# Looking up one more weight tile by gathers, with finer pacing, in a four-layer kernel on eight cores

**Profiler page.** One profiled execution on the slowest core, in us unless ns is written; L12 is line 12 of the kernel. 1 busy time (PEld: TensorE's weight loads), 2 busy tenths in 40 slices (PEclk: granted clock), 3 DMA queues, 4 the chain that ended last, 5 costly groups with the idle time before them and its releaser, 6 DMA issues.

```text
span 1652.0 us, 28176 instructions; the slowest of 8 cores (1575.4 to 1652.0 us)
## 1 busy us (share of the span) xinstructions
PE 1549.7 (94%) x10490; PEld 1414.0 (86%) x10490; DVE 1160.6 (70%) x2323; ACT 1065.5 (65%) x1695; POOL 865.8 (52%) x758
## 2 busy tenths in 40 slices
PE   6899999999899999999999999999997999999987
PEld 5788788888788999999989889899996899999975
DVE  4677667666777778777777778777787555656657
ACT  3544445454677767767767677767774677777765
POOL 2455556555566566666666666666612344445420
PEclk9999999999999999999999999999998899999998
DMA  5112221121322222222222222222230555445543
GB/s 142 34 42 73 73 69 40 29 67 29 90 54 55 67 55 55 67 55 54 67 54 54 65 56 55 65 56 55 65 93 1 166 168 164 154 153 164 156 153 110
DMA packets 101559, 133.23 MB, mean 81 GB/s; under 512 B 26576, under 2 KB 69584, under 8 KB 101424
## 3 DMA queue, kind: packets, MB, share of 16 engines
q1 hardware_dynamic: 79408, 128.58, 24.3%
q0 software_dynamic: 22016, 2.86, 4.9%
HBM read 130.77 MB, written 0.61 MB: 80 GB/s over the span
## 4 chain that ended last, share of the span: by engine, by line
PE 81%; DVE 9%; issue 4%; ACT 3%; another core or an unknown queue 2%; SPq 1%; DMA 0%; ACTq 0%; DVEq 0%
PE banks L1090 35%; PE banks L487 7%; PE banks L488 7%; PE banks L489 7%; PE bank L487 6%; PE bank L489 6%; PE bank L488 6%; DVE plain_b L1291 2%; PE banks L740 2%; ACT plain_a L813 1%; PE bank L1461 1%; PE banks L1461 1%; DVE banks L1273 1%; DVE rounded_b L1262 1%
## 5 line engine op out<-in xcount | busy, mean ns | idle before, releaser
L1047 POOL DMA_INDIRECT a_rows<-in_codebook_dram,codes_at x560 | 577.5, 1031 | 416.2 <-PE bank L489 143.9
L1090 PE MATMUL banks<-rounded_b 128*128 128x256 f32 x5504 | 697.3, 285 | 21.7 <-issue 9.5
L1090 PEld LDWEIGHTS banks<-rounded_b 128*128 128x128 f32 x5504 | 676.3, 191 | 36.8 <-issue 18.2
L1273 DVE COPY_PREDICATED banks<-plain_b,banks 128x512 f32<-128x512 int32 x344 | 238.5, 693 | 168.0 <-PE banks L1090 118.0
L1204 ACT ACTIVATE plain_b<-banks 128x512 f32<-128x512 f32 x344 | 205.3, 597 | 210.8 <-DVE banks L1273 118.0
L493 POOL TENSOR_TENSOR rounded_cl<-plain_cw,rounded_cw 128x1024 fp32r<-128x1024 f32 x64 | 153.2, 2395 | 229.6 <-ACT rounded_cw L1449 229.6
L1291 DVE COPY_PREDICATED plain_b<-plain_b 128x512 f32<-128x512 int32 (+4 forms) x435 | 248.2, 593 | 2.5 <-issue 0.8
L1194 ACT ACTIVATE rounded_b<-fp_b,one 128x1024 fp32r<-128x1024 f16 x172 | 197.1, 1146 | 0.1
L1186 ACT ACTIVATE fp_b<-fp_b,less_row 128x1024 f16<-128x1024 f16 x172 | 196.2, 1141 | 0.0
L1047 POOL DMA_INDIRECT early_b<-in_codebook_dram,codes_at x128 | 134.4, 1050 | 74.6 <-PE banks L1090 43.1
L1262 DVE TENSOR_SCALAR rounded_b<-fp_b,row_number 128x1024 fp32r<-128x1024 f16 x172 | 129.8, 754 | 1.4 <-PE bank L489 1.4
(11 more groups left out here) (203 smaller groups left out, 2898.4 us busy)
## 6 DMA issues: line engine op xcount, KB each, us to landing
fp_b<-code_rows_dram SPq DMA_DIRECT2D x86, 512.0 KB
a_rows<-in_codebook_dram,codes_at POOLq DMA_INDIRECT x560
plain_a<-in_w_q_dram SPq DMA_DIRECT2D x8, 1024.0 KB
plain_a<-in_w_o_dram SPq DMA_DIRECT2D x8, 1024.0 KB
plain_cw<-in_l_k_dram SPq DMA_DIRECT2D x16, 512.0 KB, 5.0
plain_cw<-in_l_v_dram SPq DMA_DIRECT2D x16, 512.0 KB, 4.7
plain_cw<-in_l_q_dram SPq DMA_DIRECT2D x16, 512.0 KB, 3.9
plain_cw<-in_l_g_dram SPq DMA_DIRECT2D x16, 512.0 KB, 3.7
```

Source lines behind the costliest of these rows:

```text
L1047: pool.indirect_dma_start(fetched(t)[:, at:at + CODE], None, codebook, bass.IndirectOffsetOnAxis(ap=codes_at[:, t, c:c + 1], axis=0)).then ...
L1090: op = pe.matmul(candidates(n)[:, strip, :], row_hot[:, m % HOT_RING, blk, at:at + P], part[:, blk, :], start=blk == 0 and i == 0, stop=bl ...
L1273: dve.copy_predicated(candidates(n)[:, :, 0:half], mask[:, LEVELS - 1, first + at:first + at + STRIPS].unsqueeze(2).to_broadcast([P, STRIP ...
```

**Timings so far.**

| | us |
|---|---|
| median of 3 runs (lowest) | 1650.51 (1650.32) |
| the profiled execution, its own time | 1653.81 |
| its span (slowest core, 7) | 1652.0 |
| spans of cores 0 to 3 | 1575.4 to 1579.1 |
| spans of cores 4, 5, 6 | 1605.0, 1639.9, 1622.6 |
| TensorE busy, core 7 | 1549.7 (94%) |
| VectorE busy, core 7 | 1160.6 (70%) |
| ScalarE busy, core 7 | 1065.5 (65%) |
| GpSimd busy, core 7 | 865.8 (52%) |

**Computes.**

```python
x = layernorm(x + L0_attention(x))          # 2 x 512 tokens, width 512, 32 query heads, 8 key/value heads
x = layernorm(x + L0_ffn(x))
x = layernorm(x + L1_linear_attention(x))   # 32 heads, gated, RMS-normalised
x = layernorm(x + L1_ffn(x))                # int weights with scales

def L0_ffn(x):                              # codebook: 8192 entries of 8 floats
    Wg = codebook[idx_gate].reshape(1376, 512)   # idx_gate: 1376 x 64
    Wu = codebook[idx_up].reshape(1376, 512)     # idx_up: 1376 x 64
    Wd = codebook[idx_down].reshape(512, 1376)   # idx_down: 512 x 172
    return (silu(x @ Wg.T) * (x @ Wu.T)) @ Wd.T
```

**Modification.** The up matrix of tile 7 is gathered instead of found in rounds: 752 gathers in 12 row blocks (11 of gate, one of up) and 328 rounds, 16 of them in tile 7. The row ring has six slots, five of them free from the start, and 288 gathers are issued beside attention. Beside attention there are more points at which a gather can be released; beside the rounds a gather is released at thirds of a round (rows made, halved, taken). Tile 6's products stand at the closer set of rounds. The rest of the diff renames semaphores and indexes.

```diff
@@ -55,7 +55,8 @@
 STRIPS = 4
-GATHERED_TILES = FT
+UP_GATHERED = (7,)
+GATHERED = [(k, t) for t in range(FT) for k in (0, 3) if k == 0 or t in UP_GATHERED]
 ROUND = STRIPS * P
@@ -81,8 +82,9 @@
     down, up = (2, down_rounds(t)), (3, row_codes(t) // STRIPS)
-    gate = [] if t < GATHERED_TILES else [(0, row_codes(t) // STRIPS)]
-    return gate + [up, down] if t == FT - 1 else [down] + gate + [up]
+    if (3, t) in GATHERED:
+        return [down]
+    return [up, down] if t == FT - 1 else [down, up]
 def first_round(t):
@@ -107,7 +109,7 @@
 ROUNDS_ALL = first_round(FT)
 CODE_COLS = ROUNDS_ALL * ROUND // P
 CODE_PARTS = 4
-A_RING, RING = 4, 5
+A_RING, RING = 5, 6
 CODES_RING, HOT_RING, CAND_RING = 3, 3, 3
 PAIR = 2
 PAIRS_ALL = ROUNDS_ALL // PAIR
@@ -225,7 +227,10 @@
             put(6, ("X", 3))
         else:
             put(at + 2, ("T", 0, t - 1, 0), ("W", 0, t - 1))
-            gate_at, up_at, inner_at, *down_at = (6, 9, 11, 14, 15, 17, 18) if t < last else (5, 7, 9, 11, 12, 14, 15)
+            gate_at, up_at, inner_at, *down_at = (6, 9, 11, 14, 15, 17, 18) if rounds(t) == 2 * KB * KB else (
+                5, 7, 9, 11, 12, 14, 15)
+            if (3, t - 1) in GATHERED:
+                put(at + 5, ("T", 3, t - 1, 0), ("W", 3, t - 1))
             put(at + gate_at, ("G", t - 1))
             put(at + up_at, ("U", t - 1))
             put(at + inner_at, ("I", t - 1))
...
@@ -955,10 +960,15 @@
         bits_no = numbers(b_plan, ("B",))
         blocks = all_blocks()
         block_no = {(k, t, i): j for j, (k, t, i, _, _) in enumerate(blocks)}
+        gathered_no = {matrix: n for n, matrix in enumerate(GATHERED)}
         gathered = [sem(f"b_gathered{i}") for i in range(RING)]
+
+        def turned_last(step):
+
+            return [s for s in b_plan[:b_plan.index(step)] if s[0] == "W" and s[1] != 0][-1]
         codes_loaded = [sem(f"b_codes_loaded{i}") for i in range(CODES_RING)]
         b = sems("b", "book_loaded book_high book_split entries_loaded less_row hot off hot_act cand_made bits half found "
-                      "c3 c2 c1 c0 turned gate_turned w_high w_ready g_made u_made silu inner h_high h_ready "
+                      "c3 c2 c1 c0 turned gathered_turned w_high w_ready g_made u_made silu inner h_high h_ready "
                       "down_made down_out")
         TURN_BANK, WORK_BANK = 6, 7
         CHUNKS_ALL = ROUNDS_ALL // CHUNK_ROUNDS
@@ -995,6 +1005,7 @@
                 e.wait_ge(aw_ready[k], KV_HEADS * W_PARTS[k])
         def attention_pace():
+
             at, steps = 0, []
             for step in a_plan:
@@ -1002,16 +1013,21 @@
                 if kind in "KQVO":
                     at += 48
                     steps.append((at, "unit_made", unit_no[step]))
+                    steps.append((at + (12 if kind in "VO" else 24), "unit_out", unit_no[step]))
                 elif kind == "S":
                     at += 30
-                    steps.append((at, "scores_made", head_no(*step[1:]) + 1))
+                    n = head_no(*step[1:])
+                    steps.append((at, "scores_made", n + 1))
+                    steps += [(at + 12 * q, "masked", n * TILES + q) for q in (1, 2)]
                 elif kind == "T":
                     at += 2 * len(PIECES[step[3]][1])
                     steps.append((at, "t_made", head_no(*step[1:3]) * 3 + step[3] + 1))
                 elif kind == "PV":
                     at += 3 * (4, 3, 3)[step[3]]
                     if step[3] == 2:
-                        steps.append((at, "pv_made", head_no(*step[1:3]) + 1))
+                        n = head_no(*step[1:3])
+                        steps += [(at, "pv_made", n + 1), (at + 12, "pv_hi", n + 1), (at + 24, "pv_out", n + 1)]
+            steps.sort()
             return [next((name, count) for done, name, count in steps if done * A_GATHERS >= (n + 0.5) * at)
                     for n in range(A_GATHERS)]
@@ -1021,32 +1037,32 @@
                 name, count = a_pace[n]
                 pool.wait_ge(a[name], count)
             else:
-                later = n - A_GATHERS
-                pool.wait_ge(b["cand_made"], 1 + later * LAST_GATHER_ROUND // (GATHERS_ALL - A_GATHERS))
-
-        A_GATHERS = 224
-        GATHERS_ALL = sum(row_codes(t) for t in range(FT))
+                thirds = 3 * (n - A_GATHERS) * LAST_GATHER_ROUND // (GATHERS_ALL - A_GATHERS)
+                pool.wait_ge(b[("cand_made", "half", "found")[thirds % 3]], 1 + thirds // 3)
+
+        A_GATHERS = 288
+        GATHERS_ALL = sum(row_codes(t) for _, t in GATHERED)
         a_pace = attention_pace()
         def b_gpsimd(pool):
-            for t in range(FT):
-                if t == 0:
+            for n, (_, t) in enumerate(GATHERED):
+                if n == 0:
                     pool.wait_ge(first_idx_loaded, 16)
-                if t == 1:
+                if n == 1:
                     pool.wait_ge(idx_loaded, 16)
-                if t == A_RING:
+                if n == A_RING:
                     stages_free(pool)
-                if t >= RING:
-
-                    pool.wait_ge(b["gate_turned"], t - RING + 1)
+                if n >= RING:
+
+                    pool.wait_ge(b["gathered_turned"], n - RING + 1)
                 for c in range(row_codes(t)):
-                    keep_pace(pool, t * N_CODES + c)
+                    keep_pace(pool, n * N_CODES + c)
                     at = c * CODE
-                    pool.indirect_dma_start(fetched(t)[:, at:at + CODE], None, codebook,
-                                            bass.IndirectOffsetOnAxis(ap=codes_at[:, t, c:c + 1], axis=0)
-                                            ).then_inc(gathered[t % RING], 16)
+                    pool.indirect_dma_start(fetched(n)[:, at:at + CODE], None, codebook,
+                                            bass.IndirectOffsetOnAxis(ap=codes_at[:, n, c:c + 1], axis=0)
+                                            ).then_inc(gathered[n % RING], 16)
         def b_sync(sp):
             sp.wait_ge(codes["stored"], CODE_PARTS * 16)
@@ -1094,16 +1110,20 @@
             def turn(step):
                 _, k, t, i = step
-                if k == 0:
-                    x1.wait_ready(pe, TILES)
-                    if t:
-
-                        pe.wait_ge(b["down_out"], t * TILES)
-                    pe.wait_ge(gathered[t % RING], 16 * (t // RING * N_CODES + row_codes(t)))
+                if (k, t) in gathered_no:
+                    n = gathered_no[k, t]
+                    if k == 0:
+                        x1.wait_ready(pe, TILES)
+                        if t:
+
+                            pe.wait_ge(b["down_out"], t * TILES)
+                    else:
+                        pe.wait_ge(b["w_ready"], split_order[turned_last(step)])
+                    pe.wait_ge(gathered[n % RING], 16 * (n // RING * N_CODES + row_codes(t)))
                     for i in range(row_blocks(t)):
-                        op = pe.transpose(work_bank(step)[:, i * P:(i + 1) * P], fetched(t)[:, i * P:(i + 1) * P],
+                        op = pe.transpose(work_bank(step)[:, i * P:(i + 1) * P], fetched(n)[:, i * P:(i + 1) * P],
                                           identity[:])
-                    op.then_inc(b["gate_turned"], 1)
+                    op.then_inc(b["gathered_turned"], 1)
                     return
                 j = block_no[k, t, i]
                 pe.wait_ge(b["c0"], j + 1)
@@ -1111,8 +1131,7 @@
                     x1.wait_ready(pe, TILES)
                 elif i == 0:
-                    before = ("W",) + blocks[j - 1][0:2]
-                    pe.wait_ge(b["w_ready"], split_order[before])
+                    pe.wait_ge(b["w_ready"], split_order[turned_last(step)])
                 w = block_strips(k, t)
                 rows = found_ring[j % 2][:, 0, 0:w, :].rearrange("p c j -> p (c j)")
                 pe.transpose(work_bank(step)[0:w * CODE, i * P:(i + 1) * P], rows, identity[:]
...
@@ -1993,7 +2012,7 @@
     up, gate = tiles_of_rows(a["L0_idx_up"]), tiles_of_rows(a["L0_idx_gate"])
     gate[-1] = np.pad(gate[-1], ((0, 0), (0, N_CODES - row_codes(FT - 1))))
-    idx = np.stack(gate, axis=1)
+    idx = np.stack([(gate if k == 0 else up)[t] for k, t in GATHERED], axis=1)
     by_strip = []
     for t in range(FT):
```

More of the change, by code:

```diff
@@ L372, in build @@
         rstd = sb("rstd", [P, TILES])
-        codes_at = sb("codes_at", [P, FT, N_CODES], U32)
+        codes_at = sb("codes_at", [P, len(GATHERED), N_CODES], U32)
         a_rows = sb("a_rows", [P, A_RING, ROW_COLS])
@@ L433, in build, with fetched @@
         row_hot = cut_r(HOT_RING, HI_BLOCKS, PAIR * ROUND)
-        def fetched(t):
-            slot = t % RING
+        def fetched(n):
+            slot = n % RING
             return a_rows[:, slot, :] if slot < A_RING else b_rows[:, slot - A_RING, :]
@@ L577, in small_loads @@
         def small_loads(sp):
-            sp.dma_start(codes_at[:, 1:FT, :].bitcast(I32), idx[:, 1:FT, :]).then_inc(idx_loaded, 16)
```

(7 more changed lines are left out.)

**Predicted.** The prediction took TensorE, with the loop that feeds it, to bound the code stage: 1650.5 - 30 (16 rounds removed) + 2 (64 gathers added beside attention) = 1622 us, between 1611 and 1637.

**Outcome.** The kernel now needs 4.1% more time.

The changed kernel takes 1733.44 us (median of 6 runs, 1708.68 to 1777.86) against 1651.61 us (6 runs) for the kernel before: a ratio of 1.0412, 95% interval 1.0363 to 1.0461. It is slower by 4%, where 2% faster was forecast. The profiled execution took 1708.68 us, its span is 1706.6 us.

The account below looks back on a forecast made before the run.

Parts of the forecast that it names:

- the second term: Beside attention: the 64 added gathers, 288 for 224, counted as 2 us of cost.
- Rounds lie on the path and are worth 27 to 32 us: Code stage: removing 16 rounds saves 32 us at busy time, 27 us at the chain's share; 30 us taken.
- TensorE's idle time beside attention bounds the cost: if it were all the gathers' doing, 29% more would cost 7 us; count 2: Beside attention: TensorE idles 12.2 and 10.7 us; 29% more gathers cost about 7 us at most, 2 us counted.
- It ends slower if each gather holds VectorE for its 1.03 us, 66 us in all: Beside attention: 64 gathers cost 66 us against 30 saved, 1686 us; chance of slower by over 2%: 0.04.
- Nothing for the finer pacing: Gather release points: the finer pacing was counted as costing nothing.

**Why the prediction was wrong.**

The forecast was 1622 us: 30 us saved by 16 fewer rounds (a round finds rows of the codebook by one-hot matmuls), 2 us paid for 64 more gathers (indirect DMAs that fetch such rows) beside attention, nothing for the finer pacing, that is, for more points at which a gather is released. Measured were 1733 us (median); the ratio to the kernel before is 1.0412.

The main cause is the second term. On one of the two dies, called hindered here as the other is called free, the gathers hold back TensorE's semaphore updates, the messages that a piece of its work is done, and VectorE, ScalarE and then TensorE itself stand waiting. The delay grows faster than the number of gathers: 288 in place of 224 beside attention made the slowest core reach its first code round 49 us later (490.5 us after, 441.2 before). The 288 gathers put into the old kernel, with nothing else changed, brought that delay by itself: 483.8 and 487.4 us on its two slowest cores, where the kernel with 224 gathers there, and tile 7's up rounds left out, had 428.8 to 436.1 us on the same chip. The change with the old pacing put back kept it (483.6 and 488.9 us). The old kernel with one gather in eight had no hindered die at all, 1580 us on the slowest core for 1652. Where VectorE or ScalarE stood idle and waited for TensorE, they started over 0.3 us late in 17% of cases on the hindered die before and 29% after, and in none on the free die. By what way a gather holds these messages back is not shown.

- "Rounds lie on the path and are worth 27 to 32 us": right on a die that the gathers do not disturb. There the rounds take 739.3 us for 768.2, and the cores end at 1545 us for 1577.7. On the slowest core, which the time goes by, this step failed too. With the rounds left out and no gather added the hindered die gained 18 us in the rounds; with the change, but the old pacing, its slowest core gained 13 us (808.6 us for 821.6); with the whole change it lost 7 us (828.6). That the same 464 gathers then stand beside fewer rounds is a likely reason, which no run shows by itself.
- "TensorE's idle time beside attention bounds the cost: if it were all the gathers' doing, 29% more would cost 7 us; count 2": this is the step that failed most, 2 us counted for 49 measured. The count of gathers was scaled in proportion, and the cost is not proportional. On the slowest core beside attention the 224 gathers cost about 20 us (441.2 us against 421.3 on a free core) and the 64 more another 49, or 0.77 us each. The comparison that would have warned was in the trace of the kernel before: from 40 to 440 us TensorE of core 0 idled 10.5 us, that of core 7 22.9 us, and from 500 to 900 us 0.4 and 17.2 us, with one program, and the spans of the dies differed by 3.4% at equal clocks.
- The two together are the loss of the slowest core: 49 us beside attention and 7 us in the rounds, less 2 us behind them, make the 55 us between its spans (1652.0 and 1706.6 us). Moving 64 gathers beside attention without adding any left the time about as it was (ratio 0.9999; in the profiles the slowest core ended 11 us later), as the code stage then took 21 to 30 us less; the change adds 64 and leaves 464 in the code stage.
- "It ends slower if each gather holds VectorE for its 1.03 us, 66 us in all": the size came near, the mechanism did not. VectorE's select takes 693 ns before and after, and what VectorE hands on is not late. What comes late is the news of TensorE's finished work: in one stop the updates of four finished pieces arrived together, up to 4.9 us late, while VectorE and ScalarE waited for them.
- "Nothing for the finer pacing": beside attention no cost is seen. Put alone into the old kernel it had the first round at 421 to 426 us on the hindered die; with 288 gathers the first round came at 469 to 491 us with it and at 465 to 489 without. For the code stage it stays open: the change measured 1.0412 and 1.0465 of the time before, with the old pacing put back 1.0275, the intervals touching.
- A small part of the loss may be the clock. In the stop just named TensorE idled from 278.0 to 280.8 us, and its clock stood at 1.2 GHz for 3.4 us from 280.1 us. The mean granted clock of core 1 was 0.92 and 0.95 in the two stretches of 200 us beside attention, where the hindered core 7 of before had 0.97 and 0.99: at most (0.08 + 0.05) x 200 = 26 us of lost clock, for 8 us before. But the old kernel with 288 gathers had the same late first round with 0.96 to 0.97 and 0.99 to 1.00, at most 10 us, so the delay does not need it.

The Trainium skill, page "SBUF — State Buffer", section "SBUF: two separate sides", says that engine ports and DMA ports are disjoint, so that a DMA does not slow a compute operation. The trace agrees for the operations themselves (the rounds' matmuls take 283 ns in the median on a hindered and on a free core alike); what the gathers slow lies between the operations.

The Trainium skill, page "DMA: Bandwidth & Descriptors", section "Why a DMA increments its semaphore by 16 and not by 1", says that for a DMA from GpSimd's queue all 16 engines post an increment of their own. The trace agrees: the changed kernel's 24,064 packets for 752 gathers are 32 each, and half of them, 16 a gather, are 4 bytes long. Whether these writes are what TensorE's updates queue behind, or something else in a gather, no run here tells apart.

**What to carry to other kernels.**

On eight cores read every core's span before anything else: where one die is slower than the other at the same clock, the page of the slowest core shows a cost that the program's own work does not explain, and whatever causes it must be priced before more of it is added. Here the price of an indirect DMA was not GpSimd's time but the delay of TensorE's semaphore updates, and it rose faster than the count; a trade of matmul rounds for gathers that gains 32 us on one die lost 55 us on the other. A cheap way to find such a cost is to thin the suspect out (one in eight) and see whether the dies become alike.

**What the runs showed of the hardware.**

- A semaphore update of TensorE's, 14 ns after its matmul on a free die, came up to 4.9 us late on a die where gathers were issued every 1.2 to 1.3 us, and several came at once. In the profiles before and after the change, with two gathers in the preceding 5 us 0 to 9% of TensorE's recorded updates were over 0.3 us late there, with three 8 to 49%, with four 25 to 75%; with none or one, none.
- Only TensorE's were late. On the same hindered dies, work that VectorE or ScalarE handed on was over 0.3 us late in 4 of 2,275 cases, work of TensorE's in 236 of 1,034 where the next engine stood idle for it.
- On a hindered die the trace also lacks records of semaphore updates while gathers run: 10,232 in all on core 1 after, 20,624 on core 7, with the same program; with one gather in eight, which makes fewer of them, both dies had 10,070 to 10,176. Whether the lost records and the late updates have one cause was not tried.
- In the profiles before and after the change one die was hindered, its four cores to different degrees (1605.0 to 1652.0 us before, 1645.4 to 1706.6 after), and it was not the same die: cores 4 to 7 before, cores 0 to 3 after. On the two chips of the experiments it was cores 0 to 3 in all 20 executions of the kernel before and in every profile of a variant with all its gathers, so there it did not go by the kernel. What chooses the die was not tried.
- The stretch without gathers was alike on both dies: 387 to 390 us from the last round to the end on all sixteen cores before and after, but for cores 6 and 7 after (406 us), whose granted clock was 0.81 from 1185 to 1344 us.
